# First attention: the keys' eight transfers issued by SyncE over three steps behind the weight pairs instead of in one step in front of a pair

## The chip, the cores and the metric

The kernel runs on one core of one Trainium2 chip. The metric is the device time of one execution in microseconds (us). The engines are named as the profile names them: PE is TensorE's matmul (PEld its weight load), DVE is VectorE, ACT is ScalarE, POOL is GpSimd, SP is SyncE, which only issues DMA transfers here.

## What is computed

A two-layer transformer block over 64 sequences of 64 tokens, 256 features wide. Each layer is a gated attention over a context and a gated feed-forward part. The first feed-forward part is a mixture of 64 experts, the second two matrix products with emulated 8-bit rounding. Cut to what matters here:

```
x = x + tanh(g_xattn[0]) * attention0(layernorm(x), ctx, ctx)   # 32 query heads, 8 key heads of 8 features
x = x + tanh(g_ffn[0])   * experts(layernorm(x), gate_w, gu_w, dp_w, ...)
x = x + tanh(g_xattn[1]) * attention1(layernorm(x), ctx, ctx, Wc, bc)
x = x + tanh(g_ffn[1])   * fp8_ffn(layernorm(x), w_fc, w_proj)
```

The change lies in attention0 alone. The context (64 by 64 tokens, 64 features) is its keys and its values.

## The kernel before

The program is written engine by engine, with every wait written out as a semaphore and a count. There is no scheduler: an engine's instructions run in the order of the code.

The 4096 tokens make 32 tiles of 128 tokens, that is two sequences each. The first attention is a software pipeline of one step per tile: in step t, TensorE makes the scores of tile t and the values of tile t-1, VectorE finishes tile t-2 and prepares tiles t+1 to t+3, and so on. One list of work per engine stands in a function `step` (VectorE: `first_step`), and `sweep` runs it for t from -3 to 33; steps 4 to 27 are a hardware loop of eight steps per turn, the others stand written out.

Two streams of data are fetched in that time besides x and the values:

- **Weight pairs.** The weights of the 64 experts come two at a time, one pair for each tile: pair n is 512 KB in three transfers (`pair`, L483 and L485, counted in `d_w`) into `stage[n % 2]`. In step n ScalarE, as the last thing of its step, waits for pair n and casts it to 16 bits into `region` (L777 and L778). In step n+1 GpSimd subtracts the cast from the original to get the low part, first of the gate and up weights (L629), then, after it has spread a tile's values (L645), of the down weights (L654). Each counts up `wlo_done`. After that the stage buffer is free for pair n+2: SyncE waits for `wlo_done` 2(n-1) in front of pair n, that is for the L654 of tile n-2.
- **Keys.** The transposed context is brought into `KDS`, block by block, as the score matmuls want it. One group g is the keys of four tiles, 4g to 4g+3, in eight transfers of 16 KB (`keys`, L470, counted in `d_kd[g % 2]`). There is room for two groups, so a group waits until the scores of the group two before it are done (`sc_ready`). In step t VectorE makes a 16-bit copy of the keys of tile t+2 (`short_keys`, two instructions at L1016); it waits for all eight transfers of that tile's group. Below, key copy T means the L1016 of tile T; it stands in step T-2. Both L1016 for the first tile of group g, tile 4g, therefore stand in step 4g-2.

Behind each pair SyncE also issues four transfers of zeros (`pads`, L500, 640 KB) into the DRAM buffers that the experts read later; nobody waits for these within the attention. So SyncE's list for one step n is: keys in every fourth step, the wait for `wlo_done`, pair n, pads.

TensorE's part of a step: 16-bit scores for the maxima (L1388), which VectorE reads at L991; transposes (L1440, L1449, L1426), the scores (L1402) and the values (L1416). ScalarE empties the transposes and values (L757, L767, L763) and makes the exponentials (L748). VectorE's L932 normalises the tile t+3 and needs GpSimd's `rs` (L602); VectorE's L1003 is where tile t-2 is divided by its sums, and the values of the next tile wait for it.

Of the kernel before, what the change touches and what calls it, by code (L numbers as in the profile page):

```python
# [16 lines left out]
NT = B * S // P  # L17
# [37 lines left out]
LAYERS = ((8, 8), (4, 16))  # L55
# [146 lines left out]
def flamingo_block(nc, x_in, ctx, ctxT, gates, consts, wpairs, wsmall, wshdown, wc_in, bc_in, wfc_in, wproj_in, out):  # L202
# [234 lines left out]
    with nc.Block() as block:  # L437
# [11 lines left out]
        def _(sp):  # L449
# [11 lines left out]
                    at = slice(n * rp + 2 * d, n * rp + 2 * d + 2)  # L461
                    sp.dma_start(KDS[at], consts[at, a:a + 2 * S].unsqueeze(1).to_broadcast([2, 2 * NKD, 2 * S])).then_inc(d_own, 16)

            def keys(g, layer):
                nk, d = LAYERS[layer]
                if g >= 2:
                    sp.wait_ge(A[layer]["sc_ready"], 4 * (g - 1) * nk // 2)
                for k in range(nk):
                    at = k // 2 * (2 * P // nk) + k % 2 * d
                    sp.dma_start(KDS[at:at + d, g % 2 * 8:g % 2 * 8 + 8, k % 2 * S:(k % 2 + 1) * S],  # L470
                                 ctxT[k * d:(k + 1) * d, 8 * g * S:8 * (g + 1) * S].rearrange("c (b s) -> c b s", b=8)).then_inc(d_kd[g % 2], 16)
# [6 lines left out]
            sp.wait_ge(kd_zero, 1)  # L478
            own_rows(0)
            keys(0, 0)  # L480
            values(0)
            def pair(n, dst, done):
                sp.dma_start(dst[0].rearrange("p m e i -> p (m e i)"), wpairs[:, bass.ds(n, 1), 0:KT * 2 * P].rearrange("p a w -> p (a w)")).then_inc(done, 16)  # L483
                for half in range(2):
                    sp.dma_start(dst[1][half * I:(half + 1) * I], wpairs[:, bass.ds(n, 1), KT * 2 * P:PW].rearrange("(e i) a w -> i e (a w)", e=2)).then_inc(done, 16)  # L485

            for n in range(2):
                pair(n, stage[n], d_stage[n])
            keys(1, 0)
            sp.dma_start(x[:, 4:12, :], xv[:, 4:12, :]).then_inc(d_x[1], 16)  # L490
            values(1)
# [3 lines left out]
            def pads(n):  # L495
                e0, e1 = E * n // (NPAIR - 2), E * (n + 1) // (NPAIR - 2)
                for h in range(NHALF):
                    pad = xs[h][0:E * RS, :].rearrange("(e r) w -> r e w", r=RS)[0:P]
                    for a, z in ((0, 2 * H), (2 * H, XW)):
                        sp.dma_start(pad[:, e0:e1, a:z], ZERO[:, 0:z - a].unsqueeze(1).to_broadcast([P, e1 - e0, z - a])).then_inc(d_fill, 16)  # L500
                        if n == 0:
                            sp.dma_start(xs[h][E * RS:E * RS + P, a:z], ZERO[:, 0:z - a]).then_inc(d_fill, 16)

            for n in range(2, NPAIR):
                if n % 4 == 1 and n < NT - 3:
                    keys((n + 3) // 4, 0)
                sp.wait_ge(wlo_done, 2 * (n - 1))
                if n > 2:
                    sp.wait_ge(d_w, 48 * (n - 2))
                pair(n, stage[n % 2], d_w)  # L510
                pads(n - 2)

            sp.wait_ge(A[0]["x_done"], NT)
# [856 lines left out]
        def _(pe):  # L1370
# [197 lines left out]
            def experts(g):  # L1568
                h, a = g // NG, g % NG * GT
                _, v = nc.values_load_multi_w_load_instructions(TAB[0:1, h, 0, a:a + GT], engines=[pe.engine], min_val=0, max_val=E,  # L1570
                                                                skip_runtime_bounds_check_because="the table holds 0 to E alone")
                return v
# [162 lines left out]
```

## Time and profile before

| | us |
|---|---|
| median of 3 runs (lowest, highest) | 1595.54 (1591.25, 1599.51) |
| the profiled execution, its own time | 1596.31 |
| the profiled execution, span from first to last instruction | 1594.5 |
| mean granted TensorE clock over the span | 0.792 |

The span is what the views of the trace divide up; the 1.8 us between it and the execution's own time lie outside all rows. The first attention takes the span from about 10 us to 214.5 us.

### The profile page before, as it was taken

How to read it: one execution, taken by the hardware profiler on the slowest of the kernel's cores; microseconds unless marked ns; L12 is line 12 of the kernel's file. 1: busy time of each engine (PE TensorE's matmuls, PEld its weight loads, DVE VectorE, ACT ScalarE, POOL GpSimd, SP SyncE). 2: the span in 40 equal slices, each digit the busy share in tenths (PEclk: the TensorE clock that was granted, in tenths of full speed). 3: DMA queues.
4: the chain of work that ended last, by engine and by line, in shares of the span. 5: the costliest groups of instructions: out<-in, count | busy, mean ns of one | idle time of the engine just before them, and what ended most of it. 6: DMA issues, size and time to landing. Idle time of an engine off the chain costs nothing.

```text
span 1594.5 us, 32600 instructions
## 1 busy us (share of the span) xinstructions
PE 1065.5 (67%) x9634; PEld 703.1 (44%) x9644; DVE 967.7 (61%) x2535; ACT 760.2 (48%) x1530; POOL 892.5 (56%) x886
## 2 busy tenths in 40 slices
PE   4888825553218989997877777715676666836775
PEld 2445513321116666675665555413444444512333
DVE  4889868886525565664444444425545544647998
ACT  2778824432206666664554444413433333522764
POOL 2566635777775444107777766158888888226000
PEclk9999975555559999998787787756888887968888
DMA  8677732333359999999999999744343444000011
GB/s 194 196 220 232 216 114 83 124 125 128 127 170 285 326 316 318 280 260 223 255 253 251 234 232 233 208 78 60 55 60 56 58 57 56 1 0 0 14 39 53
DMA packets 291268, 246.91 MB, mean 155 GB/s; under 512 B 125693, under 2 KB 278205, under 8 KB 290877
## 3 DMA queue, kind: packets, MB, share of 16 engines
q1 hardware_dynamic: 241980, 169.68, 41.1%
q0 software_dynamic: 49152, 75.53, 22.5%
q8 instruction: 72, 1.18, 0.3%
q14 instruction: 64, 0.52, 0.1%
HBM read 111.63 MB, written 117.77 MB: 144 GB/s over the span
## 4 chain that ended last, share of the span: by engine, by line
POOL 22%; PE 18%; DVE 16%; DMA 15%; issue 14%; SPq 8%; ACT 5%; DVEq 0%; POOLq 0%; ACTq 0%
POOL x L677 12%; DMA arena<-xs 11%; PE bank L1510 5%; PE bank L1585 4%; POOL xs L696 3%; SPq L541 3%; DVE arena L1348 3%; POOL rs L602 2%; PE bank L1614 2%; PE bank L1615 2%; DVE arena L1346 2%; PE bank L1402 1%; DMA arena<-in_wpairs 1%; SPq L528 1%; ACT arena L748 1%
## 5 line engine op out<-in xcount | busy, mean ns | idle before, releaser
L677 POOL DMA_INDIRECT x<-ys,idx x256 | 404.8, 1581 | 186.2 <-DMA ys<-arena 75.1
L696 POOL DMA_INDIRECT xs<-V x192 | 188.2, 980 | 122.0 <-DMA xs<-V 74.8
L1510 PE MATMUL bank<-arena,region 128*128 128x128 f16 x2496 | 253.0, 245 | 1.3 <-ACT arena L855 0.9
L855 ACT COPY arena<-bank 128x640 f16<-128x640 f16 x192 | 132.2, 689 | 194.4 <-PE bank L1585 190.8
L1585 PE MATMUL bank<-arena 128*128 128x128 f16 x1440 | 148.3, 243 | 108.4 <-DMA arena<-xs 104.7
L1510 PEld LDWEIGHTS bank<-arena,region 128*128 (+1 forms) x2496 | 188.2, 111 | 17.5 <-issue 3.7
L932 DVE TENSOR_SCALAR arena<-x,mv,rs 128x256 f32<-128x256 f32 (+1 forms) x96 | 53.5, 557 | 190.0 <-POOL rs L602 182.4
L1585 PEld LDWEIGHTS bank<-arena 128*128 128x128 f16 x1440 | 98.9, 109 | 117.6 <-DMA arena<-xs 81.7
L991 DVE TENSOR_REDUCE arena<-bank 128x8 f32<-128x512 f32 x192 | 122.1, 676 | 16.0 <-PE bank L1388 15.9
L748 ACT ACTIVATE arena<-bank 128x512 f32<-128x512 f32 x192 | 108.1, 604 | 45.3 <-PE bank L1402 45.0
L1416 PE MATMUL bank<-arena 128*32 128x256 f32 (+1 forms) x768 | 84.5, 436 | 64.5 <-DVE arena L1003 57.4
L1614 PE MATMUL bank<-region,arena 128*128 x384 | 112.0, 292 | 6.6 <-DVE arena L1285 1.9
L1255 DVE COPY arena<-bank 128x640 f16<-128x640 f16 x96 | 46.7, 487 | 114.5 <-PE bank L1585 112.5
L1272 DVE TENSOR_TENSOR arena<-bank,arena 64x512 f32<-64x512 f32 x96 | 66.5, 693 | 74.0 <-ACT arena L868 74.0
L1615 PE MATMUL bank<-region,arena 64*128 x384 | 110.9, 289 | 0.0
L1440 PE MATMUL bank<-cst,arena 128*128 128x128 f32 x256 | 47.8, 316 | 94.4 <-DVE arena L932 94.3
L1640 PE MATMUL bank<-region 128*128 (+1 forms) x246 | 72.0, 427 | 47.3 <-ACT arena L913 17.8
L872 ACT CAST arena<-arena 64x512 f16<-64x512 f32 x96 | 59.3, 618 | 72.8 <-DVE arena L1272 72.8
L757 ACT CAST arena<-bank 128x512 f16<-128x512 f32 x64 | 37.6, 588 | 101.6 <-PE bank L1440 101.6
L1279 DVE TENSOR_TENSOR arena<-bank,arena 128x512 f32<-128x512 f32 x96 | 66.4, 691 | 25.3 <-PE bank L1615 21.3
L696 POOL DMA_INDIRECT xs<-arena,V x64 | 64.0, 1000 | 30.3 <-issue 16.5
L1440 PEld LDWEIGHTS bank<-cst,arena 128*128 128x128 f32 x256 | 30.6, 155 | 114.2 <-DVE arena L932 70.0
(202 smaller groups left out, 2341.1 us busy)
## 6 DMA issues: line engine op xcount, KB each, us to landing
ys<-arena SPq DMA_DIRECT2D x96, 512.0 KB
arena<-xs SPq DMA_DIRECT2D x288, 160.0 KB
xs<-idx SPq DMA_DIRECT2D x52, 256.0 KB, 2.8
arena<-in_wpairs SPq DMA_DIRECT2D x32, 256.0 KB, 2.8
arena<-in_wpairs SPq DMA_DIRECT2D x64, 128.0 KB, 3.1
x<-ys,idx POOLq DMA_INDIRECT x256, 5.6
out<-arena SPq DMA_DIRECT2D x16, 256.0 KB, 2.2
xs<-idx SPq DMA_DIRECT2D x52, 64.0 KB, 2.7
```

Source lines behind the costliest of these rows:

```text
L677: pool.indirect_dma_start(tile_x(t), None, ys[t // HT], bass.IndirectOffsetOnAxis(ap=idx[:, t, k:k + 1], axis=0), compute_op=ALU.add).then ...
L696: pool.indirect_dma_start(xs[t // HT], bass.IndirectOffsetOnAxis(ap=at_row[:, t, n % 8:n % 8 + 1], axis=0), ROW[t % NROW], None).then_inc( ...
L748: act.activation(EX[4 * j + n], bank[4 + n], ACT.Exp, scale=d ** -0.5).then_inc(a["ex_ready"], 1)
L855: act.copy(XTP[g % 2][q], tpm[n % 2]).then_inc(R_["xt"], 1)
L991: dve.tensor_reduce(XG[q][:, gp * 2 * gpu:(gp + 1) * 2 * gpu, :].rearrange("p g (m w) -> p g m w", w=rp)[:, :, r * n:(r + 1) * n, 2 * d:2 ...
L1416: mm = pe.matmul(bank[1][n * cg:(n + 1) * cg, b * 256:(b + 1) * 256], VD[j][:, b, n * cg:(n + 1) * cg], EX[4 * j + n][:, b * 256:(b + 1) * ...
L1440: mm = pe.transpose(bank[0][:, g * P:(g + 1) * P], XG[(q + 2) % NXG][:, g, :], ident)
L1510: mm = pe.matmul(o, lhs(a, w, k), rhs(a, w, k), start=(n == 0), stop=(n == 3 * KT - 1))
L1585: mm = pe.transpose(tpm[n % 2][:, m, :], RAW[g % 2][q][:, m * P:(m + 1) * P], rcv("ident"))
L1614: pe.matmul(o, IH[j][:, q, :], wx, start=True, stop=False)
L1615: mm = pe.matmul(o, IL[j][0:I, q, :], wx[0:I], start=False, stop=True)
L1640: mm = pe.matmul(bank[at][:, :], WF8[:, k, f * P:(f + 1) * P], X8[:, k, bass.ds(c * CH, CH)], start=(k == 0), stop=(k == KT - 1))
```

## The change

`keys` gets two arguments, the first and the last transfer to issue. In SyncE's loop over the pairs, the call with all eight transfers, which stood at the top of every fourth step, is gone. Three of every four steps now issue a part behind their pair: transfers 0 to 2 of group g behind pair 4g-4, 3 to 5 behind pair 4g-3, and 6 and 7 behind pair 4g-2. The pads come behind the keys.

```diff
-            def keys(g, layer):
+            def keys(g, layer, first=0, last=None):
                 nk, d = LAYERS[layer]
                 if g >= 2:
                     sp.wait_ge(A[layer]["sc_ready"], 4 * (g - 1) * nk // 2)
-                for k in range(nk):
+                for k in range(first, last or nk):
...
             for n in range(2, NPAIR):
-                if n % 4 == 1 and n < NT - 3:
-                    keys((n + 3) // 4, 0)
                 sp.wait_ge(wlo_done, 2 * (n - 1))
                 if n > 2:
                     sp.wait_ge(d_w, 48 * (n - 2))
                 pair(n, stage[n % 2], d_w)
+                if 4 <= n < NT - 4 and n % 4 < 3:
+                    keys(n // 4 + 1, 0, 3 * (n % 4), min(3 * (n % 4) + 3, LAYERS[0][0]))
                 pads(n - 2)
```

It concerns groups 2 to 7; groups 0 and 1 are issued ahead of the loop as before.

SyncE's rows from the end of pair 4 to pair 5, before; L483 and L485 are a pair, L500 pads, L470 keys of group 2:

```order
L485 DMA arena<-in_wpairs 64x2x256 x2
L500 DMA xs<-idx 128x2x512
L500 DMA xs<-idx 128x2x128
L500 DMA xs<-idx 128x2x512
L500 DMA xs<-idx 128x2x128
L470 DMA KDS<-in_ctxT 8x8x64 [waits sc_ready0]
L470 DMA KDS<-in_ctxT 8x8x64 x7
L483 DMA arena<-in_wpairs 128x512 [waits d_w,wlo_done]
L485 DMA arena<-in_wpairs 64x2x256 x2
```

The same place in the changed kernel, to the second part of the keys:

```order
L485 DMA arena<-in_wpairs 64x2x256 x2
L470 DMA KDS<-in_ctxT 8x8x64 [waits sc_ready0]
L470 DMA KDS<-in_ctxT 8x8x64 x2
L500 DMA xs<-idx 128x2x512
L500 DMA xs<-idx 128x2x128
L500 DMA xs<-idx 128x2x512
L500 DMA xs<-idx 128x2x128
L483 DMA arena<-in_wpairs 128x512 [waits d_w,wlo_done]
L485 DMA arena<-in_wpairs 64x2x256 x2
L470 DMA KDS<-in_ctxT 8x8x64 [waits sc_ready0]
L470 DMA KDS<-in_ctxT 8x8x64 x2
```

Eight key transfers left the front of pair 5; three of them moved ahead, behind pair 4, and three moved back behind pair 5.

SyncE's rows at pair 6, before:

```order
L483 DMA arena<-in_wpairs 128x512 [waits d_w,wlo_done]
L485 DMA arena<-in_wpairs 64x2x256 x2
L500 DMA xs<-idx 128x2x512
L500 DMA xs<-idx 128x2x128
L500 DMA xs<-idx 128x2x512
```

The same place in the changed kernel, where the last two transfers of group 2 now stand:

```order
L483 DMA arena<-in_wpairs 128x512 [waits d_w,wlo_done]
L485 DMA arena<-in_wpairs 64x2x256 x2
L470 DMA KDS<-in_ctxT 8x8x64 [waits sc_ready0]
L470 DMA KDS<-in_ctxT 8x8x64
L500 DMA xs<-idx 128x2x512
```

Two transfers of the group moved from in front of pair 5 to behind pair 6, past two waits for `wlo_done`. The places at groups 3 to 7 repeat this.

VectorE's rows around one key copy, which are the same in both kernels (`d_kd1` counts the groups of odd number):

```order
L999 RECIPROCAL arena<-bank 128x32 [waits ot_ready0]
L1013 ISA [waits mx_ready0]
L1016 TENSOR_SCALAR arena<-KDS,cst 128x2x128 [waits d_kd1]
L1016 TENSOR_SCALAR arena<-KDS,cst 128x2x128
L1033 ISA
L1033 BN_STATS st<-x 128x6
L1003 TENSOR_TENSOR arena<-bank,arena 128x4x8x8 [waits rc_done0]
```

Nothing moved here or on TensorE, ScalarE and GpSimd; what stands behind L1016 in VectorE's order, L1003 among it, stands there in both.

## Rows read from the trace of the kernel before

**Rows 1.** The page: its first line and the chain that ended last, by engine.

```profile
span 1594.5 us, 32600 instructions
...
POOL 22%; PE 18%; DVE 16%; DMA 15%; issue 14%; SPq 8%; ACT 5%; DVEq 0%; POOLq 0%; ACTq 0%
```

**Rows 2.** Windows: us, busy us of each engine (instructions), PEclk granted clock, DMA share, GB/s.

```profile
68.60:75.50 6.90, 6.50 (x52) 3.43 (x48) 5.04 (x13) 4.62 (x9) 3.18 (x5) 0.51 0.82 247
89.90:176.90 87.00, 74.96 (x964) 44.23 (x960) 78.89 (x193) 73.71 (x144) 55.66 (x80) 1.00 0.78 231
...
181.30:188.10 6.80, 6.30 (x48) 3.78 (x50) 5.08 (x11) 4.42 (x9) 4.61 (x8) 0.50 0.79 237
```

**Rows 3.** Timeline of VectorE, 126 to 180: start us, duration us, line, operation.

```profile
134.14 0.52 DVE L1016 TENSOR_SCALAR arena<-KDS,cst 128x256 f16<-128x256 f32 x2
...
156.41 0.52 DVE L1016 TENSOR_SCALAR arena<-KDS,cst 128x256 f16<-128x256 f32 x2
...
171.91 0.51 DVE L1016 TENSOR_SCALAR arena<-KDS,cst 128x256 f16<-128x256 f32 x2
...
176.91 0.52 DVE L1016 TENSOR_SCALAR arena<-KDS,cst 128x256 f16<-128x256 f32 x2
```

**Rows 4.** Timeline of VectorE, 62 to 92.

```profile
62.59 0.51 DVE L1016 TENSOR_SCALAR arena<-KDS,cst 128x256 f16<-128x256 f32 x2
...
70.50 0.57 DVE L1016 TENSOR_SCALAR arena<-KDS,cst 128x256 f16<-128x256 f32 x2
...
78.09 1.42 DVE L1016 TENSOR_SCALAR arena<-KDS,cst 128x256 f16<-128x256 f32 x2
...
84.00 1.42 DVE L1016 TENSOR_SCALAR arena<-KDS,cst 128x256 f16<-128x256 f32 x2
...
89.91 0.52 DVE L1016 TENSOR_SCALAR arena<-KDS,cst 128x256 f16<-128x256 f32 x2
```

**Rows 5.** Timeline of GpSimd, 76 to 142; brackets: idle before it and its releaser.

```profile
84.10 1.18 POOL L629 TENSOR_TENSOR region<-arena,region 128x512 f32 x1 [0.57 <-ACT region L778]
...
88.28 1.16 POOL L654 TENSOR_TENSOR region<-arena,region 64x512 f32 x1 [0.28 <-POOL arena L645]
...
132.51 1.16 POOL L654 TENSOR_TENSOR region<-arena,region 64x512 f32 x1 [0.28 <-POOL arena L645]
```

**Rows 6.** Waits, 56 to 190: total us, times, longest.

```profile
ACT region L777 <- DMA arena<-in_wpairs: 16.7, 11, 3.6
...
DVE arena L932 <- POOL rs L602: 10.8, 8, 2.9
```

**Rows 7.** Timeline of SyncE's DMA issues, 126 to 137.

```profile
127.11 3.56 SPq L470 DMA_DIRECT2D KDS<-in_ctxT  x8
130.77 0.36 SPq L483 DMA_DIRECT2D arena<-in_wpairs  x1
...
132.48 2.23 SPq L500 DMA_DIRECT2D xs<-idx  x4
```

**Rows 8.** Chain of waits, 100 to 137: start us, length us, what.

```profile
96.89 4.00 DMA arena<-in_wpairs
...
130.37 0.31 SPq L470
...
131.82 3.11 DMA arena<-in_wpairs
```

**Rows 9.** DMA traffic, 129.9 to 131.9, in 40 slices of 0.05 us.

```profile
GB/s 82 149 77 10 0 0 20 92 108 41 5 0 36 41 92 133 82 5 0 0 20 108 133 57 10 0 0 31 102 123 62 10 0 0 0 0 41 246 82 164
```

**Rows 10.** Timeline of TensorE, 60 to 76.

```profile
67.71 0.63 PE L1449 MATMUL bank<-cst,arena 128*128 128x128 f32 x4 [2.73 <-ACT arena L757]
```

**Rows 11.** Timeline of TensorE, 132 to 142.

```profile
137.79 0.63 PE L1449 MATMUL bank<-cst,arena 128*128 128x128 f32 x4 [1.26 <-ACT arena L757]
```

**Rows 12.** Timeline of VectorE, 184 to 200.

```profile
184.97 1.41 DVE L1016 TENSOR_SCALAR arena<-KDS,cst 128x256 f16<-128x256 f32 x2
...
191.58 0.52 DVE L1016 TENSOR_SCALAR arena<-KDS,cst 128x256 f16<-128x256 f32 x2
```

## Prediction

> **What bounds the kernel now.** The page gives the span and a chain spread over all engines [rows 1], so the price has to be read in the stage that is touched. The windows come next: in 87.0 us, from key copy 12 to key copy 28, VectorE is busy for 78.89, over nine tenths, more than any other engine [rows 2]. Its timeline then gives the length of a step, from one key copy to the next. A step in which nothing is late takes 5.00 us (171.91 to 176.91, [rows 3]); the 16 steps from 89.91 to 176.91 took 87.0 [rows 3, 4], that is 5.44 each, or 21.75 for a group of four. So 1.75 us per group is what VectorE loses now, and what the change could win at most in these groups.
>
> Where is it lost? In the list of waits ScalarE's cast stands 16.7 us for weight pairs, in 11 steps, and VectorE's L932 stands 10.8 us for GpSimd's `rs` [rows 6]: a late pair makes the cast late, the cast L629, and that the `rs` behind it. SyncE's timeline shows why a pair is late: the keys of group 5 occupy it from 127.11 to 130.67, and pair 17 starts at 130.77 [rows 7]. That is the cost that the change takes away.
>
> A second loss has another cause. Some key copies take 1.42 instead of 0.51 us, and their steps 5.91 (78.09 to 84.00 to 89.91, [rows 4]). One of them starts at 84.00 while L629 starts on GpSimd at 84.10 and runs for 1.18 [rows 4, 5]: the copy ends just behind L629. I call this a collision; it costs 0.91. In those two steps no pair was waited for, so this is where the pipeline falls when pairs come in time.
>
> **The change part by part.** *Removed:* eight issues in front of a pair, 3.56 us of SyncE [rows 7]. *Added:* twelve waits for `sc_ready`, for scores of a group long done; SyncE goes through them. SyncE's work per group stays the same, one pair at 1.7 us and pads at 2.23 per step (130.77 to 132.48, and [rows 7]) plus 3.56 for the keys: 4 × 3.93 + 3.56 = 19.3 us, below 20.0. SyncE is not the bound, before or after.
>
> *Moved:* the last two of the eight transfers go behind pair 4g-2, and this is the step that decides. That pair waits for L654 of tile 4g-4. VectorE needs all eight in the same step 4g-2. For group 5: L654 of tile 16 starts at 132.51 and takes 1.16 [rows 5], so it ends at 133.67; key copy 20 starts at 134.14 [rows 3]. The distance between the two starts is 1.63. At group 3 it is 1.63 again (88.28 and 89.91, [rows 4, 5]), and at all six groups within 0.01. So pair 4g-2 can start only 0.44 us before VectorE wants the keys (1.63 - 1.16 - 0.03 for the wait), and 1.7 us of issues go ahead of them. Before, the same keys were all issued at 130.67, 3.5 us early.
>
> How long does VectorE then wait? Call it W. A lower bound: the last key transfer starts to issue about 2.1 us after the pair (1.7, a wait, one key issue of 0.35). A key transfer with nothing else in flight shows its data 0.9 to 1.1 us after its issue: the last one was issued at 130.37 [rows 8] and its burst runs from 131.25 to 131.5 [rows 9]. That gives 3.2 after the pair's start, W = 3.2 - 0.44 = 2.8. An upper bound: the keys stand behind 512 KB of the pair in the same queue. The pair's third transfer starts 1.05 after its first and lands 3.11 later, at 4.16 in all; a slow one takes 4.00 [rows 8], 5.05 in all. Some 0.4 behind the slow one is 5.4, W = 5.0. I take W = 4.1, which is some 0.4 behind the ordinary pair, because nothing in the rows shows a transfer passing another in this queue.
>
> The Trainium skill, DMA: Bandwidth & Descriptors (section "Queues, rings and completion order"), states that the write that counts up a transfer's semaphore lands only after every earlier write of that DMA engine. By that rule the keys' semaphore could not come before the pair's data on the same engines, and the wait would be at least 4.16 - 0.44 = 3.7; by the burst of the lone key transfer alone it would be 2.8. No row before shows a key transfer behind a pair.
>
> Who stands behind the wait? Everything behind L1016 in VectorE's list, L1003 first; the values on TensorE need L1003, then ScalarE, and GpSimd's next L654. So the whole pipeline stops for W, once per group, and nothing catches up, as VectorE has no slack in a step of 5.00.
>
> *TensorE's clock.* Twice in this stage the granted clock fell to half, the lower level of 1.2 GHz: 0.51 in 68.6 to 75.5 and 0.50 in 181.3 to 188.1; between, it was 1.00 [rows 2]. Ahead of the first TensorE had waited 2.73 us [rows 10]; a wait of 1.26 brought no fall [rows 11]. With W of 4.1 it stands idle for about as long in every group, so I expect the fall each time. Its price, bounded by two steps: 70.50 to 78.09 took 7.59, 2.6 over 5.00 [rows 4]; 184.97 to 191.58 took 6.61 with a collision in it, 0.7 over 5.91 [rows 12]. Middle 1.7.
>
> *Collisions.* With pairs in time, between none and both of the two other steps collide: both did at 78.09 and 84.00 [rows 4], right behind a fall of the clock; at 171.91 and 176.91 none [rows 3]. I take 1.5 of 0.91, 1.4.
>
> **The sum.** One group after: 5.0 + 4.1, then 5.0 + 1.7, then 10.0 + 1.4 = 27.2, against 21.75 now: +5.4, four times, +21.7. The first wait, at key copy 8: +4.1. The group from 62.59 to 89.91 took 27.32 already [rows 4], with a late pair and a fall of the clock: -0.1. Behind key copy 28, 176.91 to 191.58 took 14.67 with a late pair, a collision and a fall [rows 3, 12]; it becomes 5.0 + 6.7: -3.0. Together +22.6. On the profiled execution's 1596.3 us that is 1618.9; the median of the runs is 0.8 lower, so 1618. The work behind the attention is untouched.
>
> **The rivals.**
>
> *The wait alone.* No fall of the clock, no collision: a group is 5.0 + W + 15.0. With W = 4.1 this is 24.1: 4.1 - 3.2 + 4 × 2.35 - 4.7 (tail 10.0) = +5.6, 1601. With W = 2.8: 2.8 - 4.5 + 4 × 1.05 - 4.7 = -2.2, 1593. For it: the four steps from 156.41 to 176.91 took 20.5 [rows 3] without either. Against it: a wait of 2.73 was enough for the fall [rows 10].
>
> *All of it.* W = 5.0 and both steps collide: 28.5 per group, 5.0 + 1.2 + 4 × 6.8 - 3.0 = +30, 1626. Slow pairs speak for it [rows 8], but they are the fewer.
>
> *Faster.* The keys come in time after all: then late pairs are gone and nothing is put in their place. Groups of 20.0: -7.3 - 4 × 1.75 - 4.7 = -19, 1577. It needs key copy 4g to stand about 4 us further behind the L654 of tile 4g-4 than the 1.63 of now; both hang on the same step of VectorE and TensorE, so I see no way to it unless another wait opens that gap by itself.
>
> **How the numbers follow.** The likeliest case, wait, fall and one or two collisions, up to the rival with all of it: 0.78, from 1608 to 1628. The wait alone: 0.17, from 1593 to 1604. Faster: 0.05. The range leaves out the faster case and the lower part of the wait alone: 1601 to 1628. A measurement of this kernel tells about 0.5% (8 us) from no change. Slower by more: 0.78 and 0.06 of the second case, 0.84; within: 0.11; faster: 0.05.
>
> **What would show it.** In the profile after: no 3.5 us of keys in front of a pair, and ScalarE's waits for pairs down from 16.7 to a few us; in their place VectorE's L1016 waits for keys six times, some 4 us each, about 25 us in all, spaced by four steps; TensorE idle as long ahead of L1416; the granted clock at half behind several of these waits; and a first attention that ends near 237 instead of 214.5 us. I am wrong if L1016 waits less than 2 us, if the key copies of tiles 8, 12, ... 28 move further from L654 than 1.63, or if the stages behind the attention change by themselves.

## The result, and the profile after

The changed kernel takes 1624.95 us (median of 10 runs, 1621.65 to 1627.57) against 1592.86 us (1586.91 to 1600.27) of the kernel before on the same chips: ratio 1.0194, 95% interval 1.0174 to 1.0214. (Here and below the ratio and its interval come from all runs and are not the quotient of the two medians.) Slower by 32 us, as forecast in direction. The forecast was 1618, inside a range of 1601 to 1628, for a rise of 22.6 us; the rise was 1.4 times that. The total came out nearer than the rise, because the kernel before measured 2.7 us less over ten runs than the 1595.54 of three runs that the forecast was added to.

The profiled execution has a span of 1622.0 us and an own time of 1623.83 us. The list of waits of the changed kernel, 56 to 245 us (total us, times, longest), against [rows 6]:

```profile
PE bank L1416 <- DVE arena L1003: 35.2, 12, 6.3
...
DVE arena L1016 <- DMA KDS<-in_ctxT: 27.8, 6, 5.9
...
ACT region L777 <- DMA arena<-in_wpairs: 2.8, 3, 1.8
```

The casts hardly wait for pairs any more, 2.8 instead of 16.7 us, and the wait of L932 for `rs` has gone from the list. In their place VectorE waits for keys, six times, 27.8 us in all, and TensorE's values wait behind it for L1003. VectorE's timeline, 60 to 130 us (the brackets give the idle time before a row and who ended it), against [rows 3, 4]:

```profile
68.22 0.62 DVE L1016 TENSOR_SCALAR arena<-KDS,cst 128x256 f16<-128x256 f32 x2 [5.11 <-DMA KDS<-in_ctxT]
...
74.71 1.43 DVE L1016 TENSOR_SCALAR arena<-KDS,cst 128x256 f16<-128x256 f32 x2
...
80.64 0.52 DVE L1016 TENSOR_SCALAR arena<-KDS,cst 128x256 f16<-128x256 f32 x2
...
85.64 1.42 DVE L1016 TENSOR_SCALAR arena<-KDS,cst 128x256 f16<-128x256 f32 x2
...
97.55 0.62 DVE L1016 TENSOR_SCALAR arena<-KDS,cst 128x256 f16<-128x256 f32 x2 [5.92 <-DMA KDS<-in_ctxT]
...
104.04 1.43 DVE L1016 TENSOR_SCALAR arena<-KDS,cst 128x256 f16<-128x256 f32 x2
...
124.49 0.62 DVE L1016 TENSOR_SCALAR arena<-KDS,cst 128x256 f16<-128x256 f32 x2 [4.45 <-DMA KDS<-in_ctxT]
```

One sees three things: a wait in front of the key copies of tiles 8, 12 and 16 (and 20, 24, 28 behind them); 6.49 us from 68.22 to 74.71 and from 97.55 to 104.04, the step right behind a wait; and key copies of 1.4 us, the collisions. The windows show the clock (us, busy us of PE, PEld, DVE, ACT and POOL, then the granted clock, DMA share and GB/s), against [rows 2]:

```profile
68.80:75.60 6.80, 5.96 (x44) 3.52 (x48) 5.03 (x12) 2.21 (x4) 3.32 (x5) 0.50 0.18 51
75.60:96.10 20.50, 15.40 (x200) 8.86 (x192) 15.16 (x36) 16.42 (x32) 10.60 (x16) 1.00 0.71 212
96.10:103.00 6.90, 4.03 (x31) 2.13 (x32) 3.68 (x10) 1.60 (x4) 2.25 (x4) 0.51 0.33 102
```

The granted clock fell to its lower level, 1.2 GHz, near the end of each of the six waits or just behind it, and was whole between them. TensorE's timeline, 62 to 72 us, shows what it did ahead of the first fall, against [rows 10]:

```profile
69.64 1.94 PE L1416 MATMUL bank<-arena 128*32 128x256 f32 x16 [5.54 <-DVE arena L1003]
```

The last tile's row of VectorE, which ends the first attention, before and after:

```profile
213.99 0.48 DVE L1045 SCALAR_TENSOR_TENSOR x<-arena,tg,x 128x256 f32<-128x256 f32 x1
...
244.62 0.96 DVE L1045 SCALAR_TENSOR_TENSOR x<-arena,tg,x 128x256 f32<-128x256 f32 x1
```

The attention is 30.6 us longer in the two profiles. Their spans differ by 27.5 us (1594.5 and 1622.0) and the medians by 32.1, so the attention holds the whole loss. What lies behind that row takes 1380.5 us before and 1377.4 after; over all ten profiles of this document it takes 1372.6 to 1382.2. No edit touches it, so a difference of a few us between a profile and a median tells little.

### The profile page after: what moved, and what is told of

Its sections match the earlier page's. It is cut to its first block, busy times and chain, and to the rows that moved or that the text cites. A ratio compares the mean times of both kernels' runs of the same rounds, so it can differ in the third digit from the quotient of the medians.

```text
span 1622.0 us, 32600 instructions
## 1 busy us (share of the span) xinstructions
PE 1071.0 (66%) x9634; PEld 702.1 (43%) x9644; DVE 976.7 (60%) x2535; ACT 762.9 (47%) x1530; POOL 891.0 (55%) x886
## 3 DMA queue, kind: packets, MB, share of 16 engines
q8 instruction: 72, 1.18, 0.3%
## 4 chain that ended last, share of the span: by engine, by line
POOL 23%; PE 18%; DVE 16%; DMA 16%; issue 15%; SPq 9%; ACT 4%; DVEq 0%; POOLq 0%; ACTq 0%
POOL x L677 12%; DMA arena<-xs 12%; POOL xs L696 4%; PE bank L1510 4%; PE bank L1585 4%; SPq L541 3%; DVE arena L1348 3%; POOL rs L602 2%; PE bank L1416 2%; PE bank L1614 2%; PE bank L1615 2%; DVE arena L1346 2%; SPq L528 1%; DVE arena L991 1%; POOL x L637 1%
## 5 line engine op out<-in xcount | busy, mean ns | idle before, releaser
L932 DVE TENSOR_SCALAR arena<-x,mv,rs 128x256 f32<-128x256 f32 (+1 forms) x96 | 53.2, 554 | 181.0 <-POOL rs L602 177.2
L1416 PE MATMUL bank<-arena 128*32 128x256 f32 (+1 forms) x768 | 87.8, 456 | 101.7 <-DVE arena L1003 88.5
L1416 PEld LDWEIGHTS bank<-arena 128*32 128x32 f32 (+1 forms) x768 | 39.2, 135 | 128.0 <-issue 122.6
L600 POOL TENSOR_TENSOR ve<-mv,epsilon 128x1 f32<-128x1 f32 x96 | 33.7, 351 | 109.2 <-DVE mv L1039 55.6
L763 ACT COPY arena<-bank 128x512 f32<-128x512 f32 x64 | 37.9, 593 | 107.8 <-PE bank L1416 107.8
```

The source lines that it names most:

```text
L1416: mm = pe.matmul(bank[1][n * cg:(n + 1) * cg, b * 256:(b + 1) * 256], VD[j][:, b, n * cg:(n + 1) * cg], EX[4 * j + n][:, b * 256:(b + 1) * ...
```

## Experiments

Each run's median, its ratio to the kernel before on the same chip and the ratio's 95% interval are given. The kernel before took 1589.0 us beside the first four runs and 1587.6 us beside the second four, so the profile of before, of an execution of 1596.31 us, lies 7 to 9 us above its medians there.

**Three and five.** Transfers 6 and 7 one step earlier:

```diff
-                if 4 <= n < NT - 4 and n % 4 < 3:
-                    keys(n // 4 + 1, 0, 3 * (n % 4), min(3 * (n % 4) + 3, LAYERS[0][0]))
+                if 4 <= n < NT - 4 and n % 4 < 2:
+                    keys(n // 4 + 1, 0, (0, 3, 8)[n % 4], (0, 3, 8)[n % 4 + 1])
```

> The changed kernel with one thing moved: transfers 6 and 7 of a group go behind pair 4g-3 with transfers 3 to 5, one step earlier. Theory (the place of the last two is the cause): the keys land about when VectorE wants them, the six waits at L1016 fall from 27.8 us in all to under 3, and the granted clock no longer halves in the attention. What is left is late pairs gone against key copies that collide with L629: between 1586 and 1602 us, ratio 0.996 to 1.006. Rival (any key transfer behind a pair in the same queue comes late, whichever step): L1016 still waits 2 us or more per group, and the time stays above 1610 us.

Measured: 1586.60 us, ratio 0.9990 (0.9959 to 1.0022). The waits, 56 to 250 us:

```profile
ACT region L777 <- DMA arena<-in_wpairs: 13.9, 18, 1.6
...
DVE arena L1016 <- DMA KDS<-in_ctxT: 4.4, 4, 1.4
```

The loss of 32 us is gone with the place of two small transfers. Three smaller expectations missed. The keys still wait 0.9 to 1.4 us in four groups, 4.4 us in all where under 3 was expected. The clock fell once, not never (and not six times). And of the key copies from 56 to 205 us only the one at 61.65 takes over 0.75 us (1.34); the others do not collide. Their trace shows L629 starting 0.22 us or more behind each of them. Pairs are late by a little in 18 steps (13.9 / 18 = 0.8 us each), which would put it there; no run here moved the pairs by themselves to show that. In the profile its attention ends at 203.35, 10.6 us before that of before, yet its median is only 2.4 us lower. The profile of before is of an execution 7 us above the median beside this run, and the 10 runs spread from 1574.9 to 1595.8 us; how much of the 10.6 us is there in most executions was not settled.

**One late.** Only one transfer behind pair 4g-2:

```diff
-                    keys(n // 4 + 1, 0, 3 * (n % 4), min(3 * (n % 4) + 3, LAYERS[0][0]))
+                    keys(n // 4 + 1, 0, (0, 4, 7, 8)[n % 4], (0, 4, 7, 8)[n % 4 + 1])
```

> The changed kernel with four transfers behind pair 4g-4, three behind pair 4g-3, and a single one (instead of two) behind pair 4g-2. Theory (the wait is for the start of pair 4g-2 and for its data, so one late transfer costs what two cost): L1016 waits 4.2 to 4.6 us per group, and the time is within 4 us of the changed kernel, ratio 1.016 to 1.020. Rival (the cost goes with how much is late): about half of the loss comes back, ratio about 1.010.

Measured: 1622.73 us, ratio 1.0205 (1.0170 to 1.0240). The wait, 56 to 250 us:

```profile
DVE arena L1016 <- DMA KDS<-in_ctxT: 24.9, 6, 4.7
```

24.9 / 6 = 4.2 us each: half as many late transfers, the same loss. The rival falls. The trace also has the moments at which the transfers' semaphores count up: in all six waits of this kernel the keys' last count comes 0.15 to 0.22 us behind the last count of the pair ahead of them, and in the changed kernel 0.35 to 0.41 us.

**Ahead of the pair.** Transfers 6 and 7 stay behind the waits of pair 4g-2 but go in front of its data:

```diff
                 if n > 2:
                     sp.wait_ge(d_w, 48 * (n - 2))
+                if 4 <= n < NT - 4 and n % 4 == 2:
+                    keys(n // 4 + 1, 0, 6, LAYERS[0][0])
                 pair(n, stage[n % 2], d_w)
-                if 4 <= n < NT - 4 and n % 4 < 3:
-                    keys(n // 4 + 1, 0, 3 * (n % 4), min(3 * (n % 4) + 3, LAYERS[0][0]))
+                if 4 <= n < NT - 4 and n % 4 < 2:
+                    keys(n // 4 + 1, 0, (0, 3, 6)[n % 4], (0, 3, 6)[n % 4 + 1])
```

> The changed kernel with transfers 6 and 7 still behind the two waits of pair 4g-2 but in front of its three transfers. Theory (of the wait of about 4.6 us some 3 are the 512 KB of the pair ahead of them in the queue, the rest is the wait for L654): L1016 waits 1.2 to 2.0 us per group, 7 to 12 in all; TensorE's idle time falls to about that too, so the granted clock stays whole; the time falls by 18 to 28 us, to 1597 to 1607 us, ratio 1.003 to 1.009. Rival (the pair's data do not matter, a small transfer passes them, and the wait is for L654 and issue alone): L1016 still waits 4 us, the time stays above 1615 us.

Measured: 1604.27 us, ratio 1.0106 (1.0074 to 1.0138). The wait, 56 to 250 us (L1018 is L1016, two lines further down in this kernel):

```profile
DVE arena L1018 <- DMA KDS<-in_ctxT: 10.8, 6, 2.2
```

10.8 / 6 = 1.8 us each, inside the forecast; the waits are 17.0 us less in all than in the changed kernel. So 2.8 of the 4.6 us of a wait are the pair's issue and data ahead of the keys, the other 1.8 the wait for L654 and a transfer's own latency. This edit takes issue and data away together, so the wait alone does not part them. The chains of the kernels do: from the start of its issue to its last count the last key transfer takes 2.31 to 2.79 us behind the pair in one late (2.00 to 2.62 in the changed kernel) and 1.63 to 1.83 ahead of it. So the pair's data cost 0.9 us on average (0.6), less than the 1.7 of its three issues; the expectation had put some 3 down to the 512 KB. The Trainium skill, DMA: Bandwidth & Descriptors ("Queues, rings and completion order"), has the semaphore write of a transfer land behind all earlier writes of its DMA engine; the counts of the keys, 0.15 to 0.41 us behind those of the pair in all twelve waits, agree with that. The ratio came out above the forecast's 1.009, and the clock fell twice where I had expected none.

**Busy.** TensorE kept at work in the wait:

```diff
+                    if layer == 0 and not known(t) and q % 4 == 2:
+                        pe.wait_ge(a["ex_ready"], (t + 1) * npair)
+                        for n in range(22):
+                            pe.transpose(bank[7][:, n % G * P:(n % G + 1) * P], ident, ident)
                     if inside(t - 1):
                         values(t - 1, 1 - j)
```

> The changed kernel with 22 transposes of a constant added on TensorE in steps 6, 10, ... 26 behind the exponentials of the step, whose result nobody reads: TensorE is busy for some 3.4 us of the wait and idle for the rest. Theory (the halved clock behind each wait costs 1 to 1.7 us per group): the waits at L1016 stay at about 28 us in all, the granted clock stays at 1.00 in 60 to 215 us, and the time falls by 6 to 10 us, ratio 1.013 to 1.016. Rival (VectorE paces the steps, so a slower TensorE costs nothing): the clock stays whole and the time stays within 2 us of the changed kernel, ratio 1.018 to 1.021.

Measured: 1621.63 us, ratio 1.0181 (1.0128 to 1.0234), which by itself tells neither theory. Where the clock stayed whole the 22 transposes took 2.6 us, not the 3.4 expected. The clock fell in two of the six waits instead of all, where I had expected none, and the two kinds stand side by side in VectorE's timeline, 92 to 130 us:

```profile
93.94 0.61 DVE L1016 TENSOR_SCALAR arena<-KDS,cst 128x256 f16<-128x256 f32 x2 [4.37 <-DMA KDS<-in_ctxT]
...
99.05 1.43 DVE L1016 TENSOR_SCALAR arena<-KDS,cst 128x256 f16<-128x256 f32 x2
...
120.15 0.62 DVE L1016 TENSOR_SCALAR arena<-KDS,cst 128x256 f16<-128x256 f32 x2 [4.11 <-DMA KDS<-in_ctxT]
...
126.47 1.42 DVE L1016 TENSOR_SCALAR arena<-KDS,cst 128x256 f16<-128x256 f32 x2
```

Its windows, as above:

```profile
93.90:99.10 5.20, 4.62 (x58) 2.95 (x55) 4.86 (x13) 2.21 (x4) 2.29 (x4) 1.00 0.22 66
119.20:122.60 3.40, 3.40 (x18) 3.40 (x17) 2.45 (x7) 0.00 (x0) 0.74 (x2) 0.50 0.58 181
```

Behind a wait with the whole clock the step takes 5.11 us, with the halved clock 6.32 (in the changed kernel 6.37 to 6.49 in all six). The halved clock costs 1.2 to 1.4 us per group in this step, about 8 us of the 32, so a slower TensorE does cost time. That holds for the steps; that the total falls by as much is not shown. In the profile the attention ends at 240.72, 3.9 us earlier than in the changed kernel, and two more key copies between the waits collide than there (13 of 15).

**The key copy later.** VectorE's key copy behind the last two maxima of its step, in four kernels:

```diff
-                    if inside(t + 2):
-                        short_keys(t + 2, (q + 2) % NKD)
                     if inside(t + 3):
...
                         maxima(t + 1, (q + 1) % NXG, 3)
+                    if inside(t + 2):
+                        short_keys(t + 2, (q + 2) % NKD)
                     if inside(t - 2):
                         dve.wait_ge(a["on_ready"], t - 1)
```

In the kernel before:

> The kernel before, keys in front of a pair as they were, with VectorE's key copy moved from behind the reciprocal to behind the last two maxima of its step, some 1.8 us later, so that it no longer stands where L629 runs when pairs come in time. Theory (collisions of L1016 with L629 cost 0.91 us each; before had three such steps in the 16 from copy 12 to copy 28): key copies of 1.4 us become rare, the late pairs stay, and the first attention ends 2 to 6 us earlier; ratio 0.995 to 1.000. Rival (the long copies are not GpSimd's doing): they stay where they were, ratio 1.000.

Measured: 1589.38 us, ratio 1.0012 (0.9990 to 1.0035): no gain, although the attention ends at 210.64 in its profile, 3.4 us earlier, as forecast. (The expectation counts three collisions in the kernel before from copy 12 to copy 28; the trace has two, at 128.16 and 150.50.) The collisions did become rarer: of the 28 key copies from 39 us on, four take over 1 us here and seven in the kernel before. Three of the four come early (44.51, 50.61 and 62.45); of the 21 from 73.53 to 189.49 us 20 take 0.60 to 0.71 us and one 1.18. Beside each of the four L629 runs. VectorE's timeline, 130 to 165 us:

```profile
139.91 0.61 DVE L1016 TENSOR_SCALAR arena<-KDS,cst 128x256 f16<-128x256 f32 x2
...
144.75 0.61 DVE L1016 TENSOR_SCALAR arena<-KDS,cst 128x256 f16<-128x256 f32 x2
...
149.59 0.61 DVE L1016 TENSOR_SCALAR arena<-KDS,cst 128x256 f16<-128x256 f32 x2
...
154.42 0.61 DVE L1016 TENSOR_SCALAR arena<-KDS,cst 128x256 f16<-128x256 f32 x2
...
161.25 0.62 DVE L1016 TENSOR_SCALAR arena<-KDS,cst 128x256 f16<-128x256 f32 x2
```

Three steps of 4.84, shorter than the 5.00 of before, then one of 6.83 with the late pair (17.9 us of casts waiting from 56 to 250 us, 18.1 in the kernel before). The late pairs are still there. That the 3.4 us of the profile do not show in the median proves nothing either way: the work behind the attention alone differs by up to 10 us from profile to profile.

In the changed kernel:

> The changed kernel with the same move of the key copy. Theory (everything behind L1016 in VectorE's list stops with it): the wait for keys shrinks by the 1.8 us that the copy stands later, to about 2.6 us per group; L1003 and TensorE's values no longer stand behind it, so TensorE idles less and its clock falls less often; and the collisions of the other steps go. Of the changed kernel's loss of 32 us 20 to 32 come back: ratio 1.000 to 1.008. Rival (the keys' lateness alone sets the loss): only 6 times 1.8 us come back, ratio 1.013.

Measured: 1598.94 us, ratio 1.0069 (1.0039 to 1.0100). The waits, 56 to 250 us:

```profile
DVE arena L1016 <- DMA KDS<-in_ctxT: 19.0, 6, 4.7
...
ACT region L777 <- DMA arena<-in_wpairs: 9.5, 14, 1.6
```

Some 20 us come back though the waits for keys shrink by 8.8 us only, so the keys' lateness alone does not set the loss; no key copy of 1.4 us is left. Two parts of the expectation missed: the wait is 3.2 us per group and not 2.6, and the clock still fell in every group.

With three and five, and with four and four transfers behind pairs 4g-4 and 4g-3, both on the changed kernel:

> Transfers 0 to 2 behind pair 4g-4, the other five behind pair 4g-3, and the key copy moved as in the two runs beside it. Theory: no wait for keys (0.9 to 1.4 us in four groups without the move), no collisions and no keys in front of a pair: steps near 5.0 us, first attention ending 8 to 14 us before that of the kernel before; ratio 0.991 to 0.996. Rival (pairs stay late whatever the order, since SyncE has 5.7 us to issue in step 4g-3): no better than three-five without the move, 0.999.

Measured: 1579.39 us, ratio 0.9964 (0.9939 to 0.9990). No key copy waits for keys, and the attention ends at 199.75 in the profile, 14.2 us before that of before. One part missed: six key copies of 1.11 to 1.54 us remain from 56 us on, where none was expected.

Four and four, with the key copy moved as well:

```diff
+                if 4 <= n < NT - 4 and n % 4 < 2:
+                    keys(n // 4 + 1, 0, (0, 4, 8)[n % 4], (0, 4, 8)[n % 4 + 1])
```

> As the run before it with four and four transfers behind pairs 4g-4 and 4g-3, so that SyncE has 5.4 us in both steps instead of 5.0 and 5.7. Theory: as the run before it within 3 us, ratio 0.991 to 0.996; the waits for pairs at the cast are spread over two steps instead of one.

Measured: 1577.05 us, ratio 0.9950 (0.9928 to 0.9972), the fastest of all. No key copy waits for keys, the clock stays whole to the end of the attention, which comes at 199.01, and the casts wait often and little (56 to 250 us):

```profile
ACT region L777 <- DMA arena<-in_wpairs: 15.7, 17, 1.9
```

Six key copies of 0.97 to 1.52 us remain from 56 us on, each beside an L629, so collisions are not gone with the later place. Of the edits run by themselves none gives this gain: the copy later alone 1.0012, three and five alone 0.9990, both with no difference to be told; four and four alone was not run. The intervals of these two and of three and five with the copy later (0.9939 to 0.9990) touch, so how the 8 us (0.5% of 1587.6; 10.6 between the medians) divide between the place of the keys and that of the copy is not settled.

## Why the prediction came out as it did

- *The deciding step*, keys behind pair 4g-2 and its wait for L654: right, and shown by three and five (the loss goes with these two transfers), by one late and by ahead of the pair. That the keys land behind the pair's data is right too: their last count comes 0.35 to 0.41 us behind the pair's, where the prediction took 0.4.
- *The wait W* of 4.1: too small. It measured 4.6 on average, 4.0 to 4.5 in four groups and 5.1 and 5.9 in two, 27.8 instead of 24.6 us. The prediction's lower bound of 2.8 was too low by itself: it ended with the burst of a key transfer, 0.9 to 1.1 us after its issue, and a key transfer ahead of the pair takes 1.63 to 1.83 to its last count. In the two long waits SyncE was late itself. At the first, four pads of 3.21 us instead of 2.23 held pair 6 until 63.51, 0.91 us after L654 had let it go. SyncE's timeline in the changed kernel, 84 to 104 us, has the second:

```profile
85.22 1.87 SPq L483 DMA_DIRECT2D arena<-in_wpairs  x1
...
92.02 0.90 SPq L483 DMA_DIRECT2D arena<-in_wpairs  x1
```

and GpSimd's:

```profile
89.92 1.16 POOL L654 TENSOR_TENSOR region<-arena,region 64x512 f32 x1 [0.28 <-POOL arena L645]
```

  Pair 10 could have started at 91.11 (89.92 + 1.16 + 0.03) and started at 92.02, since pair 9's first issue took 1.87 instead of 0.36. "SyncE is not the bound" holds for the mean of a group, not for a slow issue in front of a tight wait.
- *Six falls of the clock*: right in number; the price 1.4 instead of 1.7 us.
- *Collisions*: too few. I gave the step that ends in the wait none and the two ahead of it 1.5; in the five groups between the waits there were 2, 1, 3, 2 and 3 in these three steps, 2.2 each. So a group measured (208.56 - 68.22) / 5 = 28.1 us, not 27.2.
- *The tail*: -3.0 forecast, -1.0 measured (36.06 us from key copy 28 to the last row at L1045, 37.08 before): all three key copies behind it collided.
- *The first wait*: 5.1 and a start 0.5 later (the copy of 57.06 collided, 1.48 us), +5.6 instead of +4.1, and the first group +2.0 instead of -0.1. Together 5.6 + 2.0 + 24.0 - 1.0 = 30.6 us for the attention against 22.6.

The mechanism stood; the term mis-sized most is the group, by 0.9 us of wait and collisions, five times over. The rivals: the wait alone fell, as the falls and collisions came. *All of it*, with 28.5 us per group, +30 and 1626 us, is nearer to the 28.1, 30.6 and 1624.95 measured than the case I called likeliest, though with more collisions than it has (2.2 instead of 2) and a shorter wait (4.6 instead of 5.0). On the three-run time that the forecast started from, the same rise would have come to 1627.6 us, only just inside the range. Of the faster case only its size can be read, and from other kernels: where the keys come in time and the copy stands later, 8 us by the ratio are won, not 19.

## What to carry to other kernels

Before a transfer is moved back in a queue, look for the row that releases the instruction now in front of it, and set its end against the start of the row that needs the transfer: here 0.44 us were left for 1.7 us of issues. Work that is spread to even out a queue must still be whole one step ahead of its reader; the last piece decides: here one transfer of 16 KB cost as much as two. And when a stall is taken away, look for what its lateness kept apart: here 11 of 15 key copies between the waits collided with GpSimd's subtraction once pairs came in time.

## What the runs showed of the hardware

- The two VectorE instructions of a key copy, 0.5 us in all, take 1.3 to 1.5 us where GpSimd's subtraction L629, 1.15 to 1.31 us long, starts close to them. In the six kernels with the copy in its old place L629 starts, at all 82 long copies from 38 us on, between 0.23 us ahead of the copy's start and 0.19 behind it; at the 86 others it starts 0.22 us or more behind or does not run beside the copy. The copy of 84.00 in the kernel before ends at 85.42, 0.14 us behind the end of its L629 (84.10 and 1.18, [rows 4, 5]). The Trainium skill, SBUF — State Buffer ("Who interferes with whom"), describes an exclusive lock on a port pair that VectorE and GpSimd share; these rows agree.
- With 22 transposes in each wait (2.6 us at the whole clock) the granted clock stayed whole in four of six waits and fell in two, at 119.19 and 173.80, 0.5 and 0.7 us after the transposes began. TensorE had been idle for 1.70 us ahead of them in all six. What tells the two kinds apart stays open.
- A 16 KB transfer takes 1.63 to 1.83 us from the start of its issue to its last semaphore count ahead of a pair of 512 KB, and 2.00 to 2.79 behind one in the same queue.
